# Value blends as 64x64 blocks on two positions of the array

### Which function is being tuned?

```python
def _L0_ffn_ref(x, Wq, Wk, Wv, Ws, Wd, Wo):      # B, T, DIM = 8, 256, 128 here; H, DH, E, K = 16, 64, 8, 2
    q = jnp.einsum('btc,hdc->bhtd', x, Wq)
    k = jnp.einsum('btc,hdc->bhtd', x, Wk)
    gate_v = jnp.einsum('btc,hec->bthe', x, Ws)
    w, sel = jax.lax.top_k(gate_v, K)
    mix_v = jnp.einsum('bthk,bthke->bthe', jax.nn.sigmoid(w), jax.nn.one_hot(sel, E, dtype=x.dtype))
    proj_v = jnp.einsum('btc,edc->bted', x, Wv)
    v = jnp.einsum('bthe,bted->bhtd', mix_v, proj_v)          # the value blend
    scores = jnp.einsum('bhid,bhjd->bhij', q * scale, k)
    probs = jax.nn.softmax(scores, axis=-1)
    attn = jnp.einsum('bhij,bhjd->bihd', probs, v)
    ...
x = x + 0.5 * ffn(layernorm(x)); x = x + attention(layernorm(x)); x = x + 0.5 * ffn(layernorm(x))
```

### What does the change do?

The four quarters of 32 rows become two halves of 64 rows. Each blend matmul now has K=64, 64 rows of output and 64 columns, on two diagonal 64x64 positions, and there are 16 in a job and not 32. The block-diagonal weights that GpSimd writes are twice as wide (4 blocks of 16 heads and not 2), so each of the four pieces has 512 elements per partition and not 256; the mask `own_pair` becomes `own_half`.

```diff
-        own_pair = sb("own_pair", [P, 2])
+        own_half = sb("own_half", [P, 4])
...
-        mix_rows = f_bdv[:, 0:NL * 2 * H].rearrange("p (l m h) -> p l m h", m=2, h=H)
+        mix_rows = f_bdv[:, 0:NL * 4 * H].rearrange("p (l m h) -> p l m h", m=4, h=H)
...
-                for q in range(NQ):
-                    step.link(pool.tensor_copy(own_pair[quarter(q), :], own16[quarter(q), 2 * q:2 * q + 2]))
+                for r in (heads(0), heads(1)):
+                    step.link(pool.tensor_copy(own_half[r, :], own16[r, 0:4] if r.start == 0 else own16[r, 4:8]))
...
                                     pool.tensor_tensor(mix_rows[:, j:j + 8, :, :],
-                                                       mixT[:, :, j:j + 8].rearrange("p h l -> p l h").unsqueeze(2).to_broadcast([P, 8, 2, H]),
-                                                       own_pair[:, :].unsqueeze(1).unsqueeze(3).to_broadcast([P, 8, 2, H]),
+                                                       mixT[:, :, j:j + 8].rearrange("p h l -> p l h").unsqueeze(2).to_broadcast([P, 8, 4, H]),
+                                                       own_half[:, :].unsqueeze(1).unsqueeze(3).to_broadcast([P, 8, 4, H]),
                                                        ALU.mult).then_inc(bdv_ready, 1)
...
                             for k in range(8):
-                                for r in (quarter(q) for q in range(NQ)):
+                                for r in (heads(0), heads(1)):
                                     last = pe.matmul(o[r, DH * k:DH * k + DH], mix_rows[r, 8 * j + k, :, :].rearrange("p m h -> p (m h)"),
                                                      pvT[r, 8 * j + k, :], start=True, stop=True)
```

More of the change, by code:

```diff
@@ L514, in chunk @@
             return slice(CH * c, CH * c + CH)
-        def quarter(q):
-            return slice(32 * q, 32 * q + 32)
         def heads(h):
```

### What did one profiled run look like?

One profiled execution on the slowest core, in us unless ns is written; L12 is line 12 of the kernel. 1 busy time (PEld: TensorE's weight loads), 2 busy tenths in 40 slices (PEclk: granted clock), 3 DMA queues, 4 the chain that ended last, 5 costly groups with the idle time before them and its releaser, 6 DMA issues.

```text
span 1039.3 us, 37950 instructions
## 1 busy us (share of the span) xinstructions
PE 944.3 (91%) x16714; PEld 743.1 (72%) x16714; DVE 720.6 (69%) x1441; ACT 521.1 (50%) x1104; POOL 214.9 (21%) x245
## 2 busy tenths in 40 slices
PE   4699999999999887999999988799999999999984
PEld 2577878777777655777777767567778787787763
DVE  4878888878887744566656546468878888788711
ACT  2255665656656443343334333145756656666551
POOL 7302121321213213112222100011221213212122
PEclk9799999999999898999999989589999999999996
DMA  5010101101011000000000001001101011010101
GB/s 125 14 20 10 22 13 21 25 8 22 14 20 24 7 2 7 3 3 3 3 3 3 3 3 22 1 3 23 25 10 22 10 21 27 8 22 14 20 3 46
DMA packets 46274, 17.00 MB, mean 16 GB/s; under 512 B 36769, under 2 KB 46113, under 8 KB 46113
## 3 DMA queue, kind: packets, MB, share of 16 engines
q1 hardware_dynamic: 45296, 14.19, 7.1%
q10 hardware_dynamic: 816, 0.39, 0.2%
HBM read 3.04 MB, written 1.05 MB: 4 GB/s over the span
## 4 chain that ended last, share of the span: by engine, by line
PE 77%; DVE 11%; issue 5%; ACT 4%; POOL 2%; DMA 1%; SPq 0%; POOLq 0%; DVEq 0%; ACTq 0%
PE bank L1259 11%; PE bank L1414 9%; PE bank L1241 9%; PE bank L1300 7%; PE bank L1264 5%; PE bank L1230 4%; PE bank L1221 4%; PE bank L1319 3%; PE bank L1327 3%; PE bank L1214 3%; PE bank L1223 2%; PE bank L1222 2%; PE bank L1243 2%; DVE negm L918 2%; PE bank L1209 2%
## 5 line engine op out<-in xcount | busy, mean ns | idle before, releaser
L918 DVE TENSOR_REDUCE negm<-bank 128x2 f32<-128x512 f32 x256 | 164.2, 683 | 35.3 <-PE bank L1230 31.8
L1032 ACT ACTIVATE PT<-bank 128x512 f32<-128x512 f32 x256 | 137.7, 611 | 57.5 <-PE bank L1243 57.0
L689 POOL TENSOR_TENSOR bdo<-maskP,own 128x512 f32<-128x512 f32 x64 | 89.9, 1437 | 297.3 <-DMA maskP<-maskT 297.3
L1259 PE MATMUL bank<-PT,v 128*32 128x256 f32 x2048 | 133.2, 402 | 5.1 <-ACT PT L1032 4.5
L912 DVE TENSOR_TENSOR qkl<-bank,qkh 128x512 fp32r<-128x512 f32 x128 | 86.2, 683 | 58.0 <-ACT qkh L1045 57.9
L1045 ACT ACTIVATE qkh<-bank 128x512 fp32r<-128x512 f32 x128 | 75.5, 602 | 87.2 <-PE bank L1223 85.2
L1259 PEld LDWEIGHTS bank<-PT,v 128*32 128x32 f32 x2048 | 91.1, 168 | 37.0 <-issue 19.9
L1038 ACT ACTIVATE attn<-bank 128x256 f32<-128x256 f32 x128 | 70.5, 658 | 84.8 <-PE bank L1259 84.8
L682 POOL TENSOR_TENSOR bdv<-mixT,own_pair 128x256 f32<-128x256 f32 x64 | 46.9, 767 | 236.8 <-DVE mixT L907 236.8
L1221 PE MATMUL bank<-xTh,Wh 128*128 128x256 f32 x256 | 90.1, 352 | 2.2 <-DVE qkl L912 1.9
L1300 PE MATMUL bank<-pvT,bdv 32*32 32x64 f32 x4096 | 74.0, 221 | 3.6 <-issue 3.3
(11 more groups left out here) (213 smaller groups left out, 1875.4 us busy)
## 6 DMA issues: line engine op xcount, KB each, us to landing
pvT<-pv SPq DMA_DIRECT2D x256, 32.0 KB
maskP<-maskT SPq DMA_DIRECT2D x64, 32.0 KB, 1.9
x<-L_attn_hidden_states SPq DMA_DIRECT2D x1, 896.0 KB, 8.8
out<-x SPq DMA_DIRECT2D x1, 896.0 KB, 4.8
bdv<-L_ffn_Wq SPq DMA_DIRECT2D x1, 512.0 KB, 4.7
bdv<-L_ffn_Wk SPq DMA_DIRECT2D x1, 512.0 KB, 6.6
bdv<-L_ffn_Wv ACTq DMA_DIRECT2D x1, 256.0 KB, 5.3
bdv<-L_ffn_Wo SPq DMA_DIRECT2D x1, 256.0 KB, 7.2
```

Of the source, the lines that this page charges most:

```text
L689: pool.tensor_tensor(bdo[:, j:j + 8, :, :], maskP[:, :, j:j + 8].rearrange("p e l -> p l e").unsqueeze(2).to_broadcast([P, 8, 8, E]), own4 ...
L918: dve.tensor_reduce(negm[:, :, DH * (h % 2) + h // 2], bank[b][:, :].rearrange("p (n j) -> p n j", n=NT), X, ALU.max, negate=True).then_in ...
L1032: act.activation(PT[:, slot + a, :, :], read(f"ST{c}{a}")[:, :].rearrange("p (t i) -> p t i", t=NT), ACT.Exp, scale=DH ** -0.5).then_inc(f ...
L1259: last = pe.matmul(o[32 * j:32 * j + 32, L * half:L * half + L], v[:, 32 * half:32 * half + 32, H * tj + h], PT[:, h % 8, tj, :], start=(t ...
```

### How fast was the old version?

| what | before |
|---|---|
| time, median of 3 (lowest to highest) | 1038.53 us (1033.77 to 1042.74) |
| time of the profiled execution | 1041.02 us |
| its span in the profile | 1039.3 us |
| busy: PE, PEld, DVE, ACT, POOL | 91%, 72%, 69%, 50%, 21% |
| chain that ended last: PE, DVE, issue, ACT, POOL | 77%, 11%, 5%, 4%, 2% |
| instructions in all, of them PE (matmuls; as many loads) | 37950, 16714 |
| L1300, value blend, matmuls | x4096, 74.0 us busy |
| L682, blend weights on POOL | x64, 46.9 us busy, mean 767 ns |

### What did the forecast say?

TensorE was taken to bound the two FFN layers, with 77% of the chain. From 1038.5 us, +12 for TensorE idleness and 0 to 3 for the blend jobs gave about 1051 us, 8 in 10 between 1038 and 1060.

### Faster or slower?

New time over old: 1.0226, so slower.

The changed kernel takes 1064.69 us (median, 1063.01 to 1065.66) against 1038.53 us (1033.77 to 1042.74): a ratio of 1.0226, 95% interval 1.0195 to 1.0257. The two medians lie 26.2 us apart, and the ratio stands for 20 to 27 us more; the time is above the range that was given, which ended at 1060. The profiled execution took 1064.1 us, its span is 1062.4 us.

The account below looks back on a forecast made before the run.

Parts of the forecast that it names:

- main wait: FFN turns: VectorE's normalize waits about 1.4 us for rstd, which stands behind GpSimd's wider blend pieces.
- TensorE's own share would hardly move: FFN blend jobs: 16 matmuls at 1.08 us against 32 at 1.03; 64 jobs give about +3 us, zero within the reading.
- GpSimd's wider pieces would make VectorE late: FFN turns: four pieces take 5.65 us against 2.93, delaying rstd, then VectorE's normalize and row maxima, then TensorE.
- TensorE was to wait for the row maxima: FFN turns: row maxima end near 298.2, not 296.83, so TensorE's next shift scores idle some 1.0 us a turn.
- The step that failed: FFN turns: rstd, behind GpSimd's pieces, ends near 296.43, not 294.35, and VectorE's normalize waits about 1.4 us for it.
- The sum, +12 for 12 turns: Six turns of each FFN have this order, each with 1.0 us of new TensorE idleness: +12 us.
- the way to 1036 us: FFN turns: VectorE's lateness absorbed as TensorE waits for ScalarE anyway, and 64x64 jobs somewhat faster than the delta layer's: about 1036 us.

### Why was the prediction right in direction and wrong in its main wait and in size?

The main cause: GpSimd's blend pieces, twice as wide (1.31 us each for 0.74 in the turns looked at), hold back the small operations with which VectorE computes mean and variance of another item at that moment. Their stretch grows from 1.98 to 4.10 us, and the residual, the normalization and the row maxima stand behind it in VectorE's order, and TensorE behind those. Two numbers show it. With the same wide pieces and the same blocks, but the pieces moved behind the normalization, the kernel took 1039.01 us for 1064.69; that move takes the queue ahead of `rstd`, GpSimd's power -1/2 of the variance, away as well. And with `rstd` left out, so that VectorE waits for nothing in GpSimd's queue but still meets the pieces, a steady turn (one item attended, one blended, one written out) took 44.15 us as in the changed kernel, for 42.85 with pieces of the old width.

- That TensorE's own share would hardly move (+3 us at most for 64 jobs at 1.08 us and not 1.03) was right. With the 64x64 blocks alone and pieces of the old width the kernel took 1042.24 us against 1041.27 of the kernel before beside it, and a turn got 0.10 us longer.
- That GpSimd's wider pieces would make VectorE late, VectorE TensorE, and the kernel slower, was right: with the wide pieces and the old 32x32 blocks it took 1064.00 us. The path was right in part only. TensorE was to wait for the row maxima behind the normalization; in a steady turn it waited 0.28 us for them, and 0.94 us for the residual, which stands ahead of the normalization and which the prediction left where it was.
- The step that failed: `rstd`, which stands behind the pieces in GpSimd's order, was to be what VectorE waits for, some 1.0 us in each of 12 turns. The queue is real, but another wait ends later: the variance that `rstd` needs was ready only 0.44 us after the last piece. With `rstd` left out, and so no queue, a steady turn still took 44.15 us. With the small statistics left out and the queue kept, it took 43.64, 0.8 us more than with pieces of the old width, and the kernel 1054.87 us; so the queue alone costs nearly what was forecast, and in the changed kernel it is hidden behind the statistics. The profile before already had the sign: two of the small operations took 0.72 and 0.73 us, as long as a piece, and their neighbours of the same size 0.15 to 0.17. The prediction took the statistics' start and end from that timeline as fixed and moved only what followed.
- The sum, +12 for 12 turns, measured +21.2 in the two traces: ten steady turns gave 12.9 us (1.4 in most, not 1.0), and the first attending turns of the two FFNs 8.3 us. These two were taken for turns like the others. They have no residual of an earlier item, TensorE takes its whole wait at once (2.60 us), and then ran at a granted clock of 0.50, for some 3 us in one and over 5 us in the other. Some 3.8 of the 8.3 us go with that clock, by an estimate from a run with the wide pieces cut in two, where the same turn took 44.20 us after an idle time of 2.69 us and no fall. The turns ahead of those, one in each FFN, gave 5.4 us that the sum didn't have at all.
- That the lateness might be absorbed, the way to 1036 us, did not happen: TensorE's wait for the row maxima grew from 9.7 to 17.8 us, and 9.3 us of waiting for the residual are new.

What stays open: how much of those two turns ahead is the pieces' doing, and why the clock fell behind some of these idle times and not behind others. In the first FFN the turn ahead took 45.34 us in the changed kernel and 41.43 before, but also 43.36 with pieces of the old width and 43.01 with the wide ones behind the normalization; it starts at 30.66 to 36.55 us in the different kernels.

### What carries over to other kernels?

Before an instruction on GpSimd is made longer, look in VectorE's timeline for what runs beside it: here an operation on two elements per partition that took as long as a GpSimd instruction was held by it, and then took as long as the wider one. The sign is in the operation's duration and not in an idle time ahead of it. Cutting the GpSimd instruction in two gained nothing where a chain of small operations met the pieces one after another (1064.86 us); moving it behind the chain, beside work that reads PSUM, gave everything back (1039.01 us). Where two waits lie close together, take each away alone: here a steady turn kept 1.3 of its 1.3 us of loss without the one and 0.8 without the other, and the second wait is seen only then.

### What did the runs show of the hardware that was not expected?

- An operation of VectorE on 128x2 elements took 1.15 to 1.31 us beside GpSimd pieces of 1.31 us and 0.16 us without them. One that came right behind such a wait passed in 0.15 us; the next, a fraction of a us later, waited for a whole piece again (1.15, 0.15, 1.31, 1.27 us in order).
- Halving GpSimd's pieces shortened each wait to 0.7 us and made five of three: 3.6 us of waiting operations against 3.7.
- An idle time of 2.60 us of TensorE was followed by over 5 us at a granted clock of 0.50 in one FFN and by some 3 us in the other, and a lateness of about 2 us cost the two turns 4.67 and 3.63 us. In the kernel with the pieces cut in two, an idle time of 2.69 us was followed by such a fall in the first FFN and by none in the second, where the turn lost 2.28 us.
